# Local attention: queries scaled on GpSimd, maxima written negated, one product for swapped halves, middle keys' values by transfers, rows turned in place

**Profiler page.** One profiled execution on the slowest core, in us unless ns is written; L12 is line 12 of the kernel. 1 busy time (PEld: TensorE's weight loads), 2 busy tenths in 40 slices (PEclk: granted clock), 3 DMA queues, 4 the chain that ended last, 5 costly groups with the idle time before them and its releaser, 6 DMA issues. The chain is left out here.

```text
span 859.6 us, 23912 instructions
## 1 busy us (share of the span) xinstructions
PE 718.1 (84%) x7870; PEld 530.1 (62%) x7870; DVE 678.0 (79%) x2051; ACT 583.8 (68%) x1750; POOL 522.1 (61%) x602
## 2 busy tenths in 40 slices
PE   5999999999989852994556568999999999999775
PEld 3666666666659741984434335566666666667564
DVE  5788888888876755553575779999999999999775
ACT  3688888888860011674242356899999999999771
POOL 4745555555542674333882388888888888888621
PEclk9999999999999865998597878999999999999999
DMA  8464444444410093332110000000000000000001
GB/s 217 139 220 171 172 168 171 169 167 167 168 57 2 29 292 121 100 111 73 44 40 1 0 1 2 2 2 2 2 2 2 3 2 2 2 2 2 2 15 36
DMA packets 62020, 61.86 MB, mean 72 GB/s; under 512 B 13275, under 2 KB 50766, under 8 KB 61774
## 3 DMA queue, kind: packets, MB, share of 16 engines
q1 hardware_dynamic: 59854, 56.17, 19.9%
q0 software_dynamic: 2048, 4.20, 1.6%
HBM read 17.55 MB, written 23.00 MB: 47 GB/s over the span
## 5 line engine op out<-in xcount | busy, mean ns | idle before, releaser
L701 POOL TENSOR_TENSOR scratch<-scratch 128x256 f32<-128x256 f32 (+1 forms) x128 | 105.7, 826 | 109.2 <-DVE scratch L1773 109.2
L1096 ACT ACTIVATE scratch<-psum,scratch 128x128 f32<-128x128 f32 x256 | 114.6, 477 | 9.0 <-DVE scratch L2123 8.8
L948 ACT ACTIVATE scratch<-psum,scratch 128x256 f32<-128x256 f32 x256 | 117.5, 479 | 3.6 <-DVE scratch L1791 3.6
L837 POOL TENSOR_TENSOR scratch<-scratch,mhalf 128x16 f32<-128x16 f32 x32 | 93.5, 2922 | 0.0
L827 POOL TENSOR_TENSOR big<-big 128x512 f32<-128x512 f32 x64 | 81.7, 1276 | 10.4 <-DVE big L2097 9.9
L1224 PE MATMUL psum<-scratch 128*64 128x256 f32 x480 | 62.1, 379 | 0.9 <-DMA scratch<-xT 0.9
L1784 DVE TENSOR_TENSOR psum<-psum,causal 128x512 f32<-128x512 f32 x64 | 44.8, 699 | 20.4 <-PE psum L1248 20.1
L1248 PE MATMUL psum<-scratch 64*128 64x128 f32 (+1 forms) x512 | 59.2, 350 | 0.0
L1274 PE MATMUL psum<-scratch 128*64 128x256 f32 (+1 forms) x512 | 55.8, 338 | 2.2 <-DVE scratch L1779 2.2
L1096 ACT ACTIVATION_READ_ACCUMULATOR scratch<-psum,scratch 128x1 f32 x256 | 57.3, 224 | 0.0
L948 ACT ACTIVATION_READ_ACCUMULATOR scratch<-psum,scratch 128x1 f32 x256 | 54.7, 213 | 0.0
(11 more groups left out here) (290 smaller groups left out, 2183.4 us busy)
## 6 DMA issues: line engine op xcount, KB each, us to landing
routed_in<-zfill SPq DMA_DIRECT2D x64, 256.0 KB, 2.2
scratch<-w_qkv SPq DMA_DIRECT2D x60, 193.0 KB, 2.2
scratch<-xT SPq DMA_DIRECT2D x60, 128.0 KB, 2.1
scratch<-routed_in SPq DMA_DIRECT2D x47, 64.0 KB, 1.8
routed_out<-scratch SPq DMA_DIRECT2D x23, 128.0 KB, 1.9
big<-in_L_ffn_W SPq DMA_DIRECT2D x1, 2048.0 KB, 8.4
stream<-in_L_attn_resid_pre SPq DMA_DIRECT2D x4, 256.0 KB, 3.5
big<-in_L_ffn_b SPq DMA_DIRECT2D x1, 1024.0 KB, 12.2
```

What stands on the lines that cost most here:

```text
L701: pool.tensor_tensor(y, y, rs[s][:, t, :].unsqueeze(2).to_broadcast([P, 2, n]), ALU.mult).then_inc(b_p, 1)
L837: pool.tensor_tensor(o, ss[:, :, j * H1:(j + 1) * H1], half, ALU.pow).then_inc((f_rq, f_rk)[j], 1)
L948: last = act.activation(pr[s][:, t, h, :], scores_of(s)[:, h, t * S:(t + 1) * S], ACT.Exp, bias=nb[s][:, 2 * t + h:2 * t + h + 1], accum_o ...
L1096: last = act.activation(p1[a][:, h, t, :], bank(SCORES[a][h])[:, t * P:(t + 1) * P], ACT.Exp, bias=nb1[a][:, h, t:t + 1], scale=rq8[m % 2] ...
```

**Starting point.**

| | before |
|---|---|
| time, median of 3 | 860.31 us |
| span of the profiled execution | 859.6 us |
| TensorE busy over the span | 718.1 us (84%) |
| VectorE busy over the span | 678.0 us (79%) |
| ScalarE busy over the span | 583.8 us (68%) |
| GpSimd busy over the span | 522.1 us (61%) |
| one power operation on GpSimd (L837), mean from 600 to 810 us | 2.908 us |
| one addition on GpSimd (L827), mean | 1.277 us |
| the two copies of middle values on GpSimd (L869, L871), mean | 0.605 and 0.612 us |
| the copy of input rows on GpSimd (L818), mean | 0.395 us |
| the two query scale operations on VectorE (L2114, L2115), mean | 0.446 and 0.162 us |
| the three rotation products on VectorE (L2095, L2096, L2097), mean | 0.676, 0.409 and 0.410 us |

**Computes.**

```python
    def _L1_ffn_ref(x, wqkv, q_scale, k_scale, wo, ln_g, ln_b, w1, b1, w2, b2):
        DIM = 128
        DEPTH = 2
        HEADS = 8
        DIM_HEAD = 64
        WINDOW = 64
        INNER = HEADS * DIM_HEAD
        HID = int(DIM * 4 * 2 / 3)
        B, N = (2, 1024)
        QK_SCALE = 8.0

        def shift_token(t):
            t1, t2 = jnp.split(t, 2, axis=-1)
            t2 = jnp.pad(t2, ((0, 0), (1, 0), (0, 0)))[:, :-1]
            return jnp.concatenate([t1, t2], axis=-1)

        def l2norm(t):
            return t / jnp.clip(jnp.linalg.norm(t, axis=-1, keepdims=True), 1e-12)

        def rotate_half(x):
            x1, x2 = jnp.split(x, 2, axis=-1)
            return jnp.concatenate([-x2, x1], axis=-1)

        def rotary_xpos(q, k):
            n = q.shape[-2]
            half_idx = jnp.arange(0, DIM_HEAD, 2, dtype=jnp.float32)
            inv_freq = 1.0 / 10000.0 ** (half_idx / DIM_HEAD)
            t = jnp.arange(n, dtype=jnp.float32)
            freqs = t[:, None] * inv_freq[None, :]
            freqs = jnp.concatenate([freqs, freqs], axis=-1)
            base = (half_idx + 0.4 * DIM_HEAD) / (1.4 * DIM_HEAD)
            power = (t - n // 2) / float(WINDOW // 2)
            scale = base[None, :] ** power[:, None]
            scale = jnp.concatenate([scale, scale], axis=-1)
            cos, sin = (jnp.cos(freqs), jnp.sin(freqs))
            q = q * cos * scale + rotate_half(q) * sin * scale
            k = k * cos / scale + rotate_half(k) * sin / scale
            return (q, k)

        def local_attention(q, k, v):
            b, h, n, d = q.shape
            w = n // WINDOW
            bq = q.reshape(b, h, w, WINDOW, d) * QK_SCALE
            bk = k.reshape(b, h, w, WINDOW, d)
            bv = v.reshape(b, h, w, WINDOW, d)

            def look_around(t):
                p = jnp.pad(t, ((0, 0), (0, 0), (1, 0), (0, 0), (0, 0)))
                return jnp.concatenate([p[:, :, :w], p[:, :, 1:]], axis=3)
            bk, bv = (look_around(bk), look_around(bv))
            bt = jnp.arange(n).reshape(w, WINDOW)
            btp = jnp.pad(bt, ((1, 0), (0, 0)), constant_values=-1)
            btk = jnp.concatenate([btp[:w], btp[1:]], axis=1)
            sim = jnp.einsum('bhwid,bhwjd->bhwij', bq, bk)
            i = bt[:, :, None]
            j = btk[:, None, :]
            mask = (i < j) | (i > j + WINDOW) | (j == -1)
            sim = jnp.where(mask, -jnp.finfo(sim.dtype).max, sim)
            attn = jax.nn.softmax(sim, axis=-1)
            out = jnp.einsum('bhwij,bhwjd->bhwid', attn, bv)
            return out.reshape(b, h, n, d)

        def _layer(x, wqkv, qs, ksc, wo, lg, lb, w1, b1, w2, b2):
            b, n, _ = x.shape
            h = shift_token(x)
            qkv = h @ wqkv
            q, k, v = jnp.split(qkv, 3, axis=-1)
            to_heads = lambda t: t.reshape(b, n, HEADS, DIM_HEAD).transpose(0, 2, 1, 3)
            q, k, v = (to_heads(q), to_heads(k), to_heads(v))
            q = l2norm(q) * qs
            k = l2norm(k) * ksc
            q, k = rotary_xpos(q, k)
            o = local_attention(q, k, v)
            o = o.transpose(0, 2, 1, 3).reshape(b, n, INNER)
            x = x + o @ wo
            h = shift_token(x)
            mu = h.mean(-1, keepdims=True)
            var = h.var(-1, keepdims=True)
            h = (h - mu) / jnp.sqrt(var + 1e-05) * lg + lb
            h = h @ w1 + b1
            a, g = jnp.split(h, 2, axis=-1)
            h = a * jax.nn.gelu(g, approximate=False)
            x = x + h @ w2 + b2
            return x
        for l in range(DEPTH):
            x = _layer(x, wqkv[l], q_scale[l], k_scale[l], wo[l], ln_g[l], ln_b[l], w1[l], b1[l], w2[l], b2[l])
        return x
# x = _layernorm(x + _L1_ffn_ref(x, ...))
```

**Modification.** Queries are scaled in place on GpSimd like the keys, after both power operations, and before TensorE turns them; the factor 8 goes into the table of query scales once, at the start. The exponential then has no scale, and one reduction with `negate=True` writes the bias, without the product that followed it. The products of the two swapped halves of the rotation become one with a reversed view. The middle keys' values are brought together by two transfers per unit on the sync queue, no longer by two GpSimd copies, and TensorE turns the input rows from where they lie, without the copy. In GpSimd's step both power operations and both scalings now stand ahead of `ln_rstd`. (Declarations of tiles and semaphores are left out.)

```diff
...
         gl = from_scratch(3, S)
         hg = from_scratch(3, S)
         UNITS = LAYERS * B
-        (f_xc, f_xT, f_hT, f_qk, f_sq, f_rot, f_add, f_ss, f_rk, f_kn, f_rq, f_rq8, f_tr, f_trs,
-         f_s, f_nb, f_e, f_p, f_r, f_pp, f_vm, f_t, f_pt0, f_pt1, f_z, f_zsb, f_wo, f_xm, f_sh, f_var, f_rstd, f_hn,
+        (f_xT, f_hT, f_qk, f_sq, f_rot, f_add, f_ss, f_kn, f_qn, f_tr, f_trs,
+         f_s, f_nb, f_e, f_p, f_r, f_pp, f_t, f_pt0, f_pt1, f_z, f_zsb, f_wo, f_xm, f_sh, f_var, f_rstd, f_hn,
          f_h2ps, f_h2, f_g, f_a, f_gl, f_hg, f_w2, f_x, f_wqk, f_wv, f_wwo, f_wf1, f_wf2) = (
              sem(f"f_{n}") for n in (
-                 "xc", "xT", "hT", "qk", "sq", "rot", "add", "ss", "rk", "kn", "rq", "rq8", "tr",
-                 "trs", "s", "nb", "e", "p", "r", "pp", "vm", "t", "pt0", "pt1", "z", "zsb", "wo", "xm", "sh", "var", "rstd",
+                 "xT", "hT", "qk", "sq", "rot", "add", "ss", "kn", "qn", "tr",
+                 "trs", "s", "nb", "e", "p", "r", "pp", "t", "pt0", "pt1", "z", "zsb", "wo", "xm", "sh", "var", "rstd",
                  "hn", "h2ps", "h2", "g", "a", "gl", "hg", "w2", "x", "wqk", "wv", "wwo", "wf1", "wf2"))
         f_vps, f_v = ([sem(f"f_{n}{t}") for t in range(TB)] for n in ("vps", "v"))
+        f_vm = [sem(f"f_vm{s}") for s in range(2)]
         layer_in = sem("layer_in")
         h_out = sem("h_out")
...
                     put(j - XB - 1, 2)
             put(TILES - 1, 1)
+
+            def window_values(m):
+                s = m % 2
+                sp_.wait_ge(f_v[1], m + 1)
+                if later(m * 2 - 2):
+                    sp_.wait_ge(f_z, m * 2 - 2)
+                sp_.dma_start(vmid[s][0:WIN, :], v1[s][0:WIN, 1, :]).then_inc(f_vm[s], 16)
+                sp_.wait_ge(f_v[0], m + 1)
+                sp_.dma_start(vmid[s][WIN:P, :], v1[s][WIN:P, 0, :]).then_inc(f_vm[s], 16)
+
+            sp_.wait_ge(f_x, B)
+            for m in range(UNITS):
+                window_values(m)
             outc = out.rearrange("b (t p) d -> p (b t) d", p=P)
             for e, (o, n) in enumerate(ENDS):
...
             half = mhalf[:].rearrange("p (t h) -> p t h", t=TB)
-            def copy_x(m):
-                if not live(m):
-                    return
-                pool.wait_ge(f_x, m + 1)
-                if later(m):
-                    pool.wait_ge(f_xT, m)
-                apart(pool)
-                pool.tensor_copy(xc[:], stream[:, bass.ds(m * TB, TB), :]).then_inc(f_xc, 1)
-
             def add_rot(m, i):
                 if not live(m):
                     return
...
                 if not live(m):
                     return
                 pool.wait_ge(f_ss, m * 2 + 2 - j)
-                if j == 0 and later(m):
-                    pool.wait_ge(f_rq8, m)
                 o = rqk[:, :, j * H1:(j + 1) * H1]
-                pool.tensor_tensor(o, ss[:, :, j * H1:(j + 1) * H1], half, ALU.pow).then_inc((f_rq, f_rk)[j], 1)
-
-            def scale_keys(m):
-                if not live(m):
-                    return
+                pool.tensor_tensor(o, ss[:, :, j * H1:(j + 1) * H1], half, ALU.pow)
                 pool.drain()
+
+            def scale(m, j):
+                if not live(m):
+                    return
                 for t in range(TB):
-                    kk = qk[m % 2][t][:, INNER:].rearrange("p (h k) -> p h k", h=H1)
-                    last = pool.tensor_tensor(kk, kk, rqk[:, t, H1:].unsqueeze(2).to_broadcast([P, H1, DH]), ALU.mult)
-                last.then_inc(f_kn, 1)
+                    y = qk[m % 2][t][:, j * INNER:(j + 1) * INNER].rearrange("p (h k) -> p h k", h=H1)
+                    last = pool.tensor_tensor(y, y, rqk[:, t, j * H1:(j + 1) * H1].unsqueeze(2).to_broadcast([P, H1, DH]),
+                                              ALU.mult)
+                last.then_inc((f_qn, f_kn)[j], 1)
             def ln_rstd(m):
                 if not live(m):
...
                 pool.wait_ge(f_r, m * 2 + a // 2 + 1)
                 pool.tensor_tensor(p1[a], p1[a], rs1[a].unsqueeze(3).to_broadcast([P, 2, TB, P]),
                                    ALU.mult).then_inc(f_pp, 1)
-
-            def window_values(m):
-                if not live(m):
-                    return
-                s = m % 2
-                for t in range(TB):
-                    pool.wait_ge(f_v[t], m + 1)
-                if later(m * 2 - 2):
-                    pool.wait_ge(f_z, m * 2 - 2)
-                pool.tensor_copy(vmid[s][0:WIN, :], v1[s][0:WIN, 1, :])
-                pool.drain()
-                pool.tensor_copy(vmid[s][WIN:P, :], v1[s][WIN:P, 0, :])
-                pool.drain().then_inc(f_vm, 1)
             def step(n):
                 add_rot(n - 1, 2)
                 inverse_norm(n - 1, 1)
                 normalise1(n - 2, 1)
                 add_rot(n - 1, 3)
-                scale_keys(n - 1)
+                inverse_norm(n - 1, 0)
                 normalise1(n - 2, 3)
+                scale(n - 1, 1)
+                scale(n - 1, 0)
                 ln_rstd(n - 3)
                 for e in ENDS_AFTER.get(n - 1, ()):
                     end_rstd1(e)
                 add_rot(n, 0)
-                inverse_norm(n - 1, 0)
                 add_rot(n, 1)
-                window_values(n - 2)
-                copy_x(n + 2)
             def end_rstd1(e):
                 pool.wait_ge(rows_var, NC + e + 1)
...
                 end_rstd(7)
             run_batches(batch, 5)
-            copy_x(0)
+            apart(pool)
             batch(6)
             add_rot(0, 0)
             batch(7)
             add_rot(0, 1)
-            copy_x(1)
             batch(8)
             batch(9)
-            copy_x(2)
             run_steps(step, last_rstds)
             end_rstd1(4)
...
                 for t in range(TB):
                     for h in range(2):
                         last = act.activation(p1[a][:, h, t, :], bank(SCORES[a][h])[:, t * P:(t + 1) * P], ACT.Exp,
-                                              bias=nb1[a][:, h, t:t + 1],
-                                              scale=rq8[m % 2][:, t, 2 * a + h:2 * a + h + 1],
-                                              accum_out=sm1[a][:, h, t:t + 1])
+                                              bias=nb1[a][:, h, t:t + 1], accum_out=sm1[a][:, h, t:t + 1])
                 last.then_inc(f_e, 1)
             def probs_out(m, half_):
...
             def turn_x(m):
                 if not live(m):
                     return
-                pe.wait_ge(f_xc, m + 1)
+                pe.wait_ge(f_x, m + 1)
                 if m == 1:
                     pe.wait_ge(f_rot, 1)
                 else:
                     freed(pe, turned_p(m - 3, 1, 0), (f_hg, m - 4, m - 5), scored(m - 3, 2), scored(m - 3, 0),
                           (f_hT, m, m - 1))
                 for t in range(TB):
-                    mm = pe.transpose(x_bank(m)[:, t * P:(t + 1) * P], xc[:, t, :], ident[:])
+                    mm = pe.transpose(x_bank(m)[:, t * P:(t + 1) * P], stream[:, m * TB + t, :], ident[:])
                 mm.then_inc(f_xT, 1)
             def project1(m, i):
...
                     if m == 0:
                         pe.wait_ge(e_y, B)
                     pe.wait_ge(f_kn, m + 1)
-                    pe.wait_ge(f_add, m * 4 + 4)
+                    pe.wait_ge(f_qn, m + 1)
                     freed(pe, projected_v(m - 1, 0), rotated(m + 1, 0), rotated(m, 0))
                     freed(pe, (f_hn, m - 1, m - 2), scored(m - 1, 3), scored(m - 1, 1), turned(m - 1, 0))
                 else:
...
                 if half_ == 0:
                     pe.wait_ge(f_v[0], m + 1)
                     pe.wait_ge(f_v[1], m + 1)
-                    pe.wait_ge(f_vm, m + 1)
+                    pe.wait_ge(f_vm[s], 32 * (m // 2 + 1))
                     freed(pe, turned(m + 1, 1), turned_p(m, 0, 0))
                 else:
                     freed(pe, rotated(m + 2, 3), projected_v(m + 1, 1), (f_xm, m, m - 1), projected_v(m, 1))
...
             end_phase(dve, 2)
             dve.wait_ge(w_in, 16 * N_W)
+            dve.tensor_scalar(qks[:, 0], qks[:, 0], 8.0, None, ALU.mult)
+            dve.drain()
             for la in range(LAYERS):
                 for j in range(2):
                     for t in range(TB):
...
                 ca = rot[:, m // B, 2 * j, t, :].unsqueeze(1).to_broadcast([P, H1, DH])
                 cb = rot[:, m // B, 2 * j + 1, t, :].unsqueeze(1).to_broadcast([P, H1, DH])
                 dve.tensor_tensor(o1, src, ca, ALU.mult)
-                dve.tensor_tensor(o2[:, :, 0:32], src[:, :, 32:64], cb[:, :, 0:32], ALU.mult)
-                dve.tensor_tensor(o2[:, :, 32:64], src[:, :, 0:32], cb[:, :, 32:64], ALU.mult).then_inc(f_rot, 1)
+                halves = lambda v: v.rearrange("p h (s k) -> p h s k", s=2)
+                dve.tensor_tensor(halves(o2), halves(src)[:, :, ::-1, :], halves(cb), ALU.mult).then_inc(f_rot, 1)
             def norm_floor(m, j):
```

(40 more changed lines are left out.)

**Predicted.** It took four nearly full engines and GpSimd's order ahead of ln_rstd to bound the last stage: 16 x 0.35 = 5.6 us, plus about 1 us at fill and drain, gives 6.6 us less, 853.7 us, range 844 to 864.

**Outcome.** New time over old: 1.0408, so slower.

The changed kernel takes 895.59 us (median of 4 runs, 892.84 to 897.30), the kernel before on the same chip 859.91 us: a ratio of 1.0408, 95% interval 1.0383 to 1.0432. It is slower by 35.7 us, where 6.6 us less were forecast. The spans of the profiled executions are 859.6 and 890.8 us; that of the changed kernel was the fastest of its four.

What follows compares the result with a forecast made beforehand.

Steps and rivals of the forecast that it cites:

- the path to the turn: Last stage, per unit: ln_rstd from about 662.4 us, normed_mid 1 us more, turn near 664.3 instead of 664.63, 0.35 us less.
- What bounds the stage: Last stage: no engine is free; TensorE and ScalarE lose almost no work, capping the gain near 0.43 us in 20.
- VectorE's relief: VectorE loses about 3.3 us of 20.87 per unit; its reciprocal ahead of ln_rstd comes about 1 us earlier.
- GpSimd's load: GpSimd loses 1.6 us of copies, gains two scalings of 1.042 us; rises about 0.5 us, still fits the period.
- The other side: Reciprocal stays at 658.04 or GpSimd's scalings hold up VectorE's products; turn 0.7 us later per unit, 871 us; slower 0.12.

**Why the prediction was wrong.**

The main cause: in the changed kernel GpSimd's scalings and additions, on 128x512 numbers in SBUF, run at the same time as VectorE's SBUF operations on the critical cycle and make them 2.5 us longer in each unit, and behind the wait that this gives TensorE its clock is halved, in most units. With the query scalings and the two key additions replaced by power operations of the same length, in the same order, the kernel took 854.1 us; the changed kernel takes 895.6 and the one before about 860 us.

A unit has two parts. From the residual sum to the turn of queries and keys, which the end of `normed_mid` releases, VectorE needs 8.95 us after the change, where it needed 6.50: the variance takes 0.62 us more, the normalisation product 0.68, `normed_mid` 1.17, together 2.5 us. From the turn to the next residual sum it is 13.12 us where the clock stays up, down from 14.35 us, of which 0.88 us are the time by which VectorE, with a fuller list, came too late to the sum before. With the falls of the clock it is 14.25 us in the mean, 1.13 us more. Together 20.85 + 2.45 - 1.23 + 1.13 = 23.20 us, the measured period.

The experiments split the loss in steps, by the distance from one `ln_rstd` to the next (mean over eight units near 600 to 790 us):

| what is taken away | period, us | step |
|---|---|---|
| nothing | 23.20 | |
| fall of TensorE's clock (its wait filled with idle products; 879.4 us) | 22.08 | -1.12 |
| hold of `normed_mid`, and with it the fall of the clock (GpSimd's key additions wait until it has ended; 869.9 us) | 21.14 | -0.94 |
| holds by query scalings and key additions both (power operations in their place; 854.1 us) | 20.06 | -1.08 |
| the kernel before | 20.85 | |

The steps come to 3.14 us, and the change without its conflicts would be 0.79 us shorter than before: 20.85 - 0.79 + 3.14 = 23.20 us. The steps aren't free of their order: with the query scalings alone replaced, the kernel still took 890.5 us, since VectorE only came earlier into the additions.

Point by point:

- *The step that failed* is the path to the turn. The prediction had VectorE's `normed_mid` start right behind GpSimd's `ln_rstd`, so that the place of `ln_rstd` in GpSimd's list decides when the turn is released, and it put `normed_mid` at 1 us. But in the repeated units `normed_mid` waits for `ln_rstd` in neither kernel: VectorE comes to it 1.15 us after the end of `ln_rstd` before and 0.55 us after it in the changed kernel, busy with its own product and gate. What sets the turn is VectorE's stretch from the residual sum on, and in it the prediction left out what GpSimd's longer row of work does to VectorE's operations: `normed_mid` takes 2.22 us in place of 1.05, the variance and the product 1.3 us more. The turn was to come 0.35 us earlier a unit; the period became 2.35 us longer.
- *What bounds the stage.* The prediction put it down to four nearly full engines, with TensorE's and ScalarE's own work as a cap on the gain near 0.43 us in 20. The cap does not hold: with power operations in place of the scalings and additions, and the same work on TensorE, the period fell by 0.79 us. What bounds the changed kernel is a cycle of waits between TensorE (turn of queries and keys, scores, values, attention output) and VectorE (residual sum to `normed_mid`).
- *VectorE's relief.* It was forecast to bring the work ahead of `ln_rstd` forward by about 1 us, and the part of a unit from the turn to the residual sum did shrink by 1.23 us, as above. That the gain would be partly spent on waiting for GpSimd is what the run with power operations shows: 0.39 us a unit. The forecast of 853.7 us lies near that run's 854.1 us, measured on a chip where the kernel before takes 862.6 us, but not near the changed kernel's time.
- *GpSimd's load.* Forecast to rise by 0.5 us a unit and to fit. It fits: GpSimd is not full after the change, and waits 2.8 us in each unit for a rotation. This was right and beside the point.
- *The other side.* The forecast named this mechanism as a part of its strongest rival, hold-ups of VectorE by the longer stretch of scalings, priced the rival at 0.7 us a unit, 871 us, and gave slower a chance of 0.12. The mechanism was the right one and mis-sized, and the additions were not in it: it measured 2.5 us of holds and 1.1 us of clock. A row that showed holds stood in the profile before: a product on four numbers took 0.16 us beside an idle GpSimd and up to 1.02 us beside an addition.
- *The side parts.* Merged product, transfers and rows turned in place alone give 854.1 us, 8.5 us less than the 862.6 us before on that chip; the scaling alone gives 900.2 us, 37.6 us more. The two do not add up to the 35.7 us of the whole: beside the scaling the side parts save only about 2 us.

The Trainium skill, in "SBUF — State Buffer", section "Who interferes with whom", says that GpSimd and VectorE share one pair of SBUF ports, that a VectorE operation with two SBUF inputs contends for it with a GpSimd operation that reads SBUF, that one in a two-port mode does too (`tensor_scalar` on SBUF data can be in one), and that the operation that comes second is then blocked until the first has ended. The traces agree: the product with two SBUF inputs (0.69 to 1.37 us) and the scalar operations on SBUF data (0.30 to 1.05 us) are held; the scalar operations that read PSUM (0.33 us) are not, nor are the reductions of 128x512 numbers (0.67 to 0.68 us beside an addition, a scaling or an idle GpSimd).

**What to carry to other kernels.**

When work is moved to GpSimd, lay its operations over VectorE's in time and look for pairs that both work on SBUF; that GpSimd's list fits in the period says nothing about that. What may lie beside GpSimd's wide additions and products are VectorE's PSUM reads and reductions, and a wait that keeps GpSimd idle through a short critical piece can pay: with GpSimd's key additions made to wait until `normed_mid` had ended the changed kernel took 869.9 us in place of 895.6. Count a new wait of TensorE twice: here one of 1.4 us cost up to 1.6 us more in the clock behind it (periods of 23.64 us, where those with the clock up took 22.08 us). And before a wait for another engine is taken as what sets a time, look whether anyone waits there: `ln_rstd` was done 1.15 us before VectorE came for it in the kernel before.

**What the runs showed of the hardware.**

- A power operation on GpSimd does not hold VectorE up. In the kernel before, a 2.91 us one ran over `normed_mid`, whose SBUF parts took 0.30 us; power operations of 1.09 and 1.32 us, put in place of the query scalings and key additions, left them at 0.310 us in the mean, where additions of 1.27 us made them 0.897 us. The section of the Trainium skill named above has the ports held for the whole of an instruction; for the additions and scalings that agrees, for the power operation the measurement differs and decides. All power operations here have 2 to 16 columns and the operations that hold have 512, so whether it is the operation or the few numbers is not separated.
- It works both ways: `ln_rstd`, a power operation on 128x2 numbers, took 1.14 us where it started while VectorE's product with two SBUF inputs was running, and 0.69 to 0.71 us elsewhere (in the kernel before it starts 0.07 us ahead of that product and takes 0.71 us).
- TensorE's clock fell to 0.50 behind a stretch in which it was busy for 0.60, 0.71 and 0.00 us in three consecutive windows of 1 us (652 to 655 us). With 0.65, 0.71 and 0.82 us (the changed kernel with the key additions made to wait) it stayed at 1.00. But with 0.53, 0.71 and 0.00 us (630 to 633 us of the changed kernel) it stayed at 1.00 too, so the work just before does not decide alone; what else does is not shown. The Trainium skill's "TensorE: Matmul & The Clock Gate", section "HAM oscillation — how this bites in real kernels", tells of a kernel whose clock falls anew at each wait for data; this trace has that pattern in most units, not in all.
- A transfer of 128 KB within SBUF takes 2.3 us from issue to landing (profile of the kernel after); of the 32 transfers one was waited for, by TensorE, for 0.9 us.
